# A two-layer gated cross-attention kernel: head norms summed in pairs, context probabilities transposed in pairs

## The chip, the cores and the metric

The kernel runs on one core of one Trainium2 chip. The metric is the device time of one execution in microseconds; the kernel before was timed three times: 1563.41, 1564.26 and 1566.52 us, median 1564.26 us.

## The reference, cut to what matters

```python
x = x + tanh(g_xattn[0]) * L0_xattn(layernorm(x), ctx, Wq, Wk, Wv, Wo, q_norm_w, k_norm_w)
x = x + tanh(g_ffn[0])   * L0_ffn(layernorm(x), router_weight, router_bias, expert_bias)
x = x + tanh(g_xattn[1]) * L1_xattn(layernorm(x), ctx, mask, Wq, Wk, Wv, Wo, q_norm_w, k_norm_w)
x = x + tanh(g_ffn[1])   * L1_ffn(layernorm(x), weight, bias)
# both attentions: 4 sequences of 256 tokens, width 512, 32 query heads in 8 groups, head size 128
q = rms_norm(x @ Wq);  k = rms_norm(kv @ Wk);  v = kv @ Wv          # rms_norm over the 128 of one head
probs = softmax(q @ k.T / sqrt(128));  out = (probs @ v) @ Wo
# layer 0: kv = the 64 context rows and the 256 tokens; layer 1: kv = the 64 context rows alone
```

All is float32. The part that the change touches most is `rms_norm` of the queries: for every token and head, the sum of the squares of 128 projected numbers.

## The kernel before

Every large product is made of three matmuls (`three`, L272 to L276: low by high, high by low, high by high part); each operand lies in SBUF as a `hi` and a `lo` tile, of type fp32r in the rows.

**Order of the work.** Both attentions run in units, 8 per head group and 64 per layer. A unit is one sequence with two of the group's four heads; a *slot* is one step of a software pipeline, written out by hand for each engine (`slot(g, s)`, s from 0 to 7), with six groups in a hardware loop. Each engine runs its list strictly in order and they meet in counting semaphores. In slot s TensorE (PE) holds, for layer 0: half the scores of unit u, the transposes of unit u-1's probabilities, the projection of a later query half-head k = u+4, the transposes of the context probabilities, the other half of the scores, the output projection of unit u-3, the values of unit u-1, the sums of squares of k, and key and value projections for the next group (two in an even slot, one in slots 3 and 7, none in slots 1 and 5). Six fill slots (g = -1) project the first queries and keys.

**The query norm before** (`query_sums`, `query_var`, `query_norm_pool`). The projection leaves a half-head transposed in a PSUM bank: 128 rows are the 128 numbers of a head, 512 columns are tokens. ScalarE (ACT) copies it (L620, L1002) and squares it into `sq` (L622, L1004); VectorE (DVE) then writes the low half (L705, L1090). PE makes the sum over the 128 partitions with four matmuls against a column of ones, `sq` as the stationary operand, one output column each (L485, L855); they stand at the end of the slot. VectorE scales them (L667, L1041) and GpSimd (POOL) takes the power -1/2 of four columns (L291). This is done once per slot.

**Context blocks in layer 0.** GpSimd multiplies the probabilities by 1/sum (L392) in three steps: a copy of the 64 context columns, the 256 token columns, the 64 context columns again. So a 128-column block with the context twice is transposed for each of four (head, query tile) pairs (L448, j = 2), copied and split like the others, and multiplied with `vc_top` (context values over zeros) and `vc_both` (high values over low values; L463, L464).

**Banks.** In layer 0 the sums use `o_bank[s % 2]`, which also holds the values; in layer 1 the upper columns of `t_bank[s % 2]`.

**Layer 1** has 64 keys per unit. A slot there: scores (L874), in slots 3 and 7 a key projection and in slot 6 the value projection of the context, the query projection, transposes (L922), `vw` = values times output weights (three matmuls into `o_bank[0]`, split by L1028 and L1107), the output (`d_bank`), and the sums.

## Time and profile before

| | us |
|---|---|
| median of the three timed runs | 1564.26 |
| profiled execution: its own time | 1564.27 |
| profiled execution: span | 1562.5 |
| PE busy | 1439.8 (92%) |
| PE weight loads busy | 1225.6 (78%) |
| VectorE busy | 988.0 (63%) |
| GpSimd busy | 822.7 (53%) |
| ScalarE busy | 750.2 (48%) |

The profiled execution has 1.8 us outside its span. Its stages by the page's slices: preparation up to about 60 us, attention of layer 0 up to about 890, the router layer up to about 985, attention of layer 1 up to about 1490, the last layer to the end. The chain of work that ended last lies on PE for 82% of the span and on VectorE for 10%. Matmuls overlap: a matmul's own duration (some 400 ns for 512 columns) is longer than the distance from its start to the next one's start, and that distance is what a matmul costs.

### The profile page before, as it was taken

To read this page: it belongs to the slowest core of one execution; us is meant where nothing else is said; L and a number is where in the kernel's file an instruction comes from. 1 tells how busy PE (TensorE), PEld (TensorE's weight loads), DVE (VectorE), ACT (ScalarE), POOL (GpSimd) and SP (SyncE) were. 2 spreads that over 40 slices of the span, in tenths; PEclk is the share of its full clock that TensorE was granted. 3 is DMA by queue.
4 is the path that set the end of the run, shared out by engine and by line. 5 is a ranking of instruction groups with operands and counts; after the bars stand their busy time and mean duration, and the time that the engine had idled before them with its cause. 6 is when DMAs were issued, how large, how long until landed. Compare 5 with 4: busy or idle time off the path is not lost.

```text
span 1562.5 us, 26992 instructions
## 1 busy us (share of the span) xinstructions
PE 1439.8 (92%) x8198; PEld 1225.6 (78%) x8200; DVE 988.0 (63%) x2325; ACT 750.2 (48%) x2041; POOL 822.7 (53%) x975
## 2 busy tenths in 40 slices
PE   6999999999999999999999773899999999999836
PEld 5878888888888888888888641788888888888722
DVE  5355555555565555555555569477777777777777
ACT  3454555555554555554555421455555555555410
POOL 5475574664654754755645236365555555555133
PEclk9999999999999999999999996899999999999865
DMA  3010010100100100101100011011110210210001
GB/s 116 8 54 15 14 42 15 34 27 7 47 20 0 54 13 0 54 13 34 34 14 1 1 48 40 28 48 42 48 47 27 60 40 27 63 38 21 1 0 54
DMA packets 27381, 48.69 MB, mean 31 GB/s; under 512 B 3841, under 2 KB 3969, under 8 KB 27330
## 3 DMA queue, kind: packets, MB, share of 16 engines
q1 hardware_dynamic: 27330, 48.06, 9.8%
q8 instruction: 27, 0.44, 0.1%
q14 instruction: 24, 0.20, 0.0%
HBM read 45.95 MB, written 2.10 MB: 31 GB/s over the span
## 4 chain that ended last, share of the span: by engine, by line
PE 82%; DVE 10%; ACT 3%; POOL 2%; issue 2%; DMA 1%; SPq 0%; ACTq 0%; DVEq 0%; POOLq 0%
PE q_bank L274 9%; PE q_bank L276 9%; PE q_bank L275 9%; PE d_bank L274 6%; PE d_bank L276 6%; PE d_bank L275 6%; PE t_bank L448 5%; PE s_bank L874 4%; PE t_bank L855 3%; PE o_bank L274 3%; PE o_bank L276 3%; PE o_bank L275 3%; PE o_bank L485 3%; PE s_bank L274 2%; PE s_bank L276 2%; PE s_bank L275 2%
## 5 line engine op out<-in xcount | busy, mean ns | idle before, releaser
L392 POOL TENSOR_TENSOR probs<-probs,rs 128x256 f32<-128x256 f32 (+1 forms) x192 | 194.3, 1040 | 354.6 <-DVE rs L730 354.6
L591 ACT ACTIVATE probs<-s_bank,nb,rq 128x320 f32<-128x320 f32 x256 | 156.4, 617 | 149.0 <-DVE nb L687 148.9
L274 PE MATMUL q_bank<-xT_lo,wq_hi 128*128 128x512 f32 x480 | 201.8, 420 | 2.7 <-DVE vc_both L755 2.0
L291 POOL TENSOR_TENSOR rq<-rq_var,mhalf 128x4 f32<-128x4 f32 x128 | 130.1, 1016 | 125.7 <-DVE rq_var L1041 119.1
L275 PE MATMUL q_bank<-xT_hi,wq_lo 128*128 128x512 f32 x480 | 192.7, 402 | 0.0
L276 PE MATMUL q_bank<-xT_hi,wq_hi 128*128 128x512 f32 x480 | 192.5, 401 | 0.0
L601 ACT CAST pT_hi<-t_bank 128x512 fp32r<-128x512 f32 x192 | 107.3, 593 | 61.1 <-PE t_bank L448 61.1
L696 DVE TENSOR_TENSOR pT_lo<-t_bank,pT_hi 128x512 fp32r<-128x512 f32 x192 | 125.7, 681 | 12.1 <-ACT pT_hi L601 12.0
L448 PE MATMUL t_bank<-ident,probs 128*128 128x128 f32 x768 | 106.7, 276 | 13.7 <-POOL probs L392 8.4
L705 DVE TENSOR_TENSOR qT_lo<-q_bank,qT_hi 128x512 fp32r<-128x512 f32 x60 | 41.5, 692 | 114.7 <-ACT sq L622 114.7
L683 DVE TENSOR_REDUCE nmx<-s_bank 128x1 f32<-128x320 f32 x256 | 112.8, 482 | 0.9
L1107 DVE TENSOR_TENSOR vw_lo<-o_bank,vw_hi 64x512 fp32r<-64x512 f32 x128 | 88.2, 689 | 39.8 <-ACT vw_hi L1028 39.0
L274 PEld LDWEIGHTS q_bank<-xT_lo,wq_hi 128*128 128x128 f32 x480 | 93.0, 194 | 23.3 <-DVE vc_both L755 4.8
L276 PEld LDWEIGHTS q_bank<-xT_hi,wq_hi 128*128 128x128 f32 x480 | 92.1, 192 | 22.5
L448 PEld LDWEIGHTS t_bank<-ident,probs 128*128 128x128 f32 x768 | 89.5, 142 | 24.1 <-POOL probs L392 10.8
L275 PEld LDWEIGHTS q_bank<-xT_hi,wq_lo 128*128 128x128 f32 x480 | 92.6, 193 | 17.0
L274 PE MATMUL d_bank<-wo_lo,oT_hi 128*128 128x512 f32 x256 | 101.5, 396 | 2.6 <-DVE oT_lo L736 1.5
L736 DVE TENSOR_TENSOR oT_lo<-o_bank,oT_hi 128x512 fp32r<-128x512 f32 x64 | 44.3, 692 | 92.1 <-ACT oT_hi L632 92.1
L276 PE MATMUL d_bank<-wo_hi,oT_hi 128*128 128x512 f32 x256 | 100.8, 394 | 0.0
L275 PE MATMUL d_bank<-wo_hi,oT_lo 128*128 128x512 f32 x256 | 100.7, 393 | 0.0
L833 POOL TENSOR_TENSOR pn<-pn,rs 128x256 f32<-128x256 f32 x64 | 39.2, 613 | 115.6 <-DVE rs L1098 115.6
L1002 ACT CAST qT_hi<-q_bank 128x512 fp32r<-128x512 f32 x60 | 35.5, 591 | 134.4 <-PE q_bank L276 134.4
(278 smaller groups left out, 4201.4 us busy)
## 6 DMA issues: line engine op xcount, KB each, us to landing
raw_a<-in_wq SPq DMA_DIRECT2D x64, 256.0 KB, 2.6
raw_a<-in_wkv SPq DMA_DIRECT2D x32, 256.0 KB, 2.7
raw_o<-in_wo SPq DMA_DIRECT2D x32, 256.0 KB, 2.8
raw_o<-in_wo SPq DMA_DIRECT2D x8, 512.0 KB, 3.5
raw_a<-in_wo SPq DMA_DIRECT2D x8, 512.0 KB, 3.5
xs<-in_x SPq DMA_DIRECT2D x8, 256.0 KB, 4.9
out<-xs SPq DMA_DIRECT2D x8, 256.0 KB, 2.0
rows_in<-in_fw SPq DMA_DIRECT2D x1, 1024.0 KB, 5.4
```

Of the source, the lines that this page charges most:

```text
L274: pe.matmul(dst, lhs[0], rhs[1], start=start, stop=False)
L275: pe.matmul(dst, lhs[1], rhs[0], start=False, stop=False)
L276: return pe.matmul(dst, lhs[0], rhs[0], start=False, stop=stop)
L291: pool.tensor_tensor(rq[:, s % 4, half * 4:half * 4 + 4], rq_var[:, s % 2, :], mhalf[:, 0:4], ALU.pow).then_inc(L.rq_ready, 1)
L392: return pool.tensor_tensor(dst, src, r.unsqueeze(2).to_broadcast([P, 4, n]), ALU.mult)
L448: mm = pe.transpose(t_bank[(par * KT + j) % 2][:, c * P:(c + 1) * P], probs[:, par, c, j * P:(j + 1) * P], ident[:, :])
L591: act.activation(probs[:, par, j, 0:320], s_bank[j % 2][:, 0:320], ACT.Exp, bias=nb[:, par, j:j + 1], scale=rq[:, head, tile:tile + 1], ac ...
L601: act.copy(pT[0][:, j, :], t_bank[(pv * KT + j) % 2][:, :])\
L683: dve.tensor_reduce(nmx[:, par, j:j + 1], s_bank[j % 2][:, 0:320], AX.X, ALU.max, negate=True)\
L696: dve.tensor_tensor(pT[1][:, j, :], t_bank[(pv * KT + j) % 2][:, :], pT[0][:, j, :].bitcast(F32), ALU.subtract).then_inc(L.t_lo, 1)
L874: mm = pe.matmul(s_bank[par][:, j * P:(j + 1) * P], q[:, 2 * hp + (pos + b) % 2, tok:tok + P], kT1[:, b, :, :].rearrange("p a k -> p (a k) ...
L1107: ins = dve.tensor_tensor(lo, o_bank[0][rows, :], hi.bitcast(F32), ALU.subtract)
```

## The change

Query norm, both layers. ScalarE squares a half-head in two instructions of 64 partitions: rows 0 to 63 and rows 64 to 127 land on the same 64 partitions of `sq`, one beside the other. The head of an even slot takes partitions 0 to 63, that of the odd slot behind it 64 to 127. GpSimd adds the two blocks once per pair (`query_fold_pool`). Four matmuls against `pair_ones` (two columns, each one for 64 partitions) give the sums of both heads; VectorE and GpSimd then scale and take the power of eight columns at once. In layer 0 this stands at the end of odd slots, in layer 1 in the even slot behind them, right after the query projection.

Context blocks, layer 0. GpSimd writes the scaled context columns of the two heads side by side into `pctx` (no copy, the large step goes first). Two transposes instead of four give a block with head 0 on partitions 0 to 63 and head 1 on 64 to 127, 256 columns. ScalarE and VectorE put high values on the upper and low values on the lower 64 partitions of one tile `pc`, in two instructions of 64x256 each. The value matmuls read `pc` twice, against `vc_lo` (low context values over zeros) and `vc_dup` (high values twice).

The constants grow by `pair_ones` (three small memsets on GpSimd). The diff, cut to its core (renamed constants, declarations and the removed bodies of the old `query_sums` and `query_var` left out; `three` and the slots are above):

```diff
         def query_norm_pool(pool, L, g, s):
 
-            for s in delayed(g, s):
-                k = g * SLOTS + s + 4
-                if exists(k, UNITS):
-                    half = (s // 4 + 1) % 2
-                    pool.wait_ge(L.ssq_var, k + 1)
-                    pool.tensor_tensor(rq[:, s % 4, half * 4:half * 4 + 4], rq_var[:, s % 2, :], mhalf[:, 0:4],
-                                       ALU.pow).then_inc(L.rq_ready, 1)
+            p = query_pair(g, s)
+            if s % 2 and exists(p, PAIRS_Q):
+                half, head = (s // 4 + 1) % 2, s % 4 - 1
+                pool.wait_ge(L.ssq_var, p + 1)
+                pool.tensor_tensor(rq[:, head:head + 2, half * 4:half * 4 + 4], rq_var[:, :, :].rearrange("p t h -> p h t"),
+                                   mhalf[:, :].rearrange("p (h t) -> p h t", h=2), ALU.pow).then_inc(L.rq_ready, 1)
...
+        def query_fold_pool(pool, L, g, s):
+
+            k = g * SLOTS + s + 4
+            if s % 2 and exists(k, UNITS):
+                pool.wait_ge(L.sq_done, k + 1)
+                pool.tensor_tensor(sq[:, 0, :], sq[:, 0, :], sq[:, 1, :], ALU.add).then_inc(L.sq_sum, 1)
+
+        def query_square(act, L, g, s):
+
+            k, pos = g * SLOTS + s + 4, s % 2
+            if pos == 0:
+                wait(act, L.ssq_mm, query_pair(g, s))
+            for r in range(2):
+                ins = act.activation(sq[pos * 64:pos * 64 + 64, r, :], query_bank(g, s)[r * 64:r * 64 + 64, :], ACT.Square)
+            ins.then_inc(L.sq_done, 1)
+
+        def query_sums(pe, L, g, s, dst):
+
+            p = query_pair(g, s)
+            pe.wait_ge(L.sq_sum, p + 1)
+            wait(pe, L.ssq_var, p)
+            for i in range(4):
+                mm = pe.matmul(dst[:, 2 * i:2 * i + 2], sq[:, 0, i * P:(i + 1) * P], pair_ones[:, :], start=True, stop=True)
+            mm.then_inc(L.ssq_mm, 1)
...
+        def query_var(dve, L, g, s, src):
+
+            p = query_pair(g, s)
+            dve.wait_ge(L.ssq_mm, p + 1)
+            wait(dve, L.rq_ready, p)
+            dve.tensor_scalar(rq_var[:, :, :].rearrange("p t h -> p (t h)"), src, 1.0 / HD, L.eps, ALU.mult, ALU.add)\
+                .then_inc(L.ssq_var, 1)
...
+                query_fold_pool(pool, L, g, s)
...
-                    scaled(p4[:, :, 320:384], p4[:, :, 256:320], 64).then_inc(L.dup_done, 1)
                     scaled(p4[:, :, 0:256], p4[:, :, 0:256], 256).then_inc(L.pn_ready, 1)
-                    pool.wait_ge(L.dup_done, u + 1)
-                    scaled(p4[:, :, 256:320], p4[:, :, 256:320], 64).then_inc(L.pc_ready, 1)
+                    pool.tensor_tensor(pctx[:, par, :, :, :].rearrange("p q h k -> p h q k"),
+                                       p4[:, :, 256:320].rearrange("p (h q) k -> p h q k", h=2),
+                                       r.rearrange("p (h q) -> p h q", h=2).unsqueeze(3).to_broadcast([P, 2, 2, CTX]),
+                                       ALU.mult).then_inc(L.pc_ready, 1)
...
-                    for c in range(4):
-                        mm = pe.transpose(t_bank[(par * KT + j) % 2][:, c * P:(c + 1) * P],
-                                          probs[:, par, c, j * P:(j + 1) * P], ident[:, :])
+                    bank = t_bank[(par * KT + j) % 2]
+                    if j < 2:
+                        for c in range(4):
+                            mm = pe.transpose(bank[:, c * P:(c + 1) * P], probs[:, par, c, j * P:(j + 1) * P],
+                                              ident[:, :])
+                    else:
+                        for qt in range(2):
+                            mm = pe.transpose(bank[:, qt * P:(qt + 1) * P],
+                                              pctx[:, par, qt, :, :].rearrange("p h k -> p (h k)"), ident[:, :])
...
-                pe.matmul(dst, vc_both[:, b, :], pT[0][:, 2, :], start=False, stop=True).then_inc(L.pv_mm, 1)
+                pe.matmul(dst, vc_lo[:, b, :], pc[:, :], start=False, stop=False)
+                pe.matmul(dst, vc_dup[:, b, :], pc[:, :], start=False, stop=True).then_inc(L.pv_mm, 1)
 
             def project_q(g, k, s):
...
-                    if not even:
+                    if even:
+                        wait(pe, L.ssq_var, query_pair(g, s - 1) + 1, PAIRS_Q)
+                    else:
                         wait(pe, L.kt_lo, n, NB)
                     values(v, s, kv_need)
...
-                    query_sums(g, k, s)
+                if not even and exists(k, UNITS):
+                    wait(pe, L.o_lo, g * SLOTS + (s - 1))
+                    query_sums(pe, L, g, s, o_bank[1])
                 if exists(n, NB):
...
-                        act.copy(pT[0][:, j, :], t_bank[(pv * KT + j) % 2][:, :])\
-                            .then_inc(L.t_hi, 1)
+                        bank = t_bank[(pv * KT + j) % 2]
+                        if j < 2:
+                            act.copy(pT[0][:, j, :], bank[:, :]).then_inc(L.t_hi, 1)
+                        else:
+                            for h in range(2):
+                                ins = act.copy(pc[0:CTX, h * SEQ:(h + 1) * SEQ], bank[h * CTX:(h + 1) * CTX, 0:SEQ])
+                            ins.then_inc(L.t_hi, 1)
...
-                    act.activation(sq[:, :], query_bank(g, s)[:, :], ACT.Square).then_inc(L.sq_done, 1)
+                    query_square(act, L, g, s)
...
-                        dve.tensor_tensor(pT[1][:, j, :], t_bank[(pv * KT + j) % 2][:, :],
-                                          pT[0][:, j, :].bitcast(F32), ALU.subtract).then_inc(L.t_lo, 1)
+                        bank = t_bank[(pv * KT + j) % 2]
+                        if j < 2:
+                            dve.tensor_tensor(pT[1][:, j, :], bank[:, :], pT[0][:, j, :].bitcast(F32), ALU.subtract)\
+                                .then_inc(L.t_lo, 1)
+                        else:
+                            for h in range(2):
+                                cols_h = slice(h * SEQ, (h + 1) * SEQ)
+                                ins = dve.tensor_tensor(pc[CTX:P, cols_h], bank[h * CTX:(h + 1) * CTX, 0:SEQ],
+                                                        pc[0:CTX, cols_h].bitcast(F32), ALU.subtract)
+                            ins.then_inc(L.t_lo, 1)
...
+                    query_var(dve, L, g, s, o_bank[1][:, 0:8])
                 if exists(n, NB):
...
+                            top = vc_dup[0:CTX, bn, :].bitcast(F32)
+                            dve.tensor_copy(vc_dup[CTX:P, bn, :], top)
+                            dve.tensor_tensor(vc_lo[0:CTX, bn, :], vc_raw[:, bn % 2, :], top, ALU.subtract)\
                                 .then_inc(L.kv_free, 1)
             run_slots(dve, slot)
...
+                query_norm_pool(pool, L, g, s - 1)
                 if exists(u, UNITS):
...
-                        query_sums(g, k - 1, s - 1)
+                if s % 2 == 0 and exists(query_pair(g, s - 1), PAIRS_Q):
+                    wait(pe, L.t_lo, u - 1)
+                    query_sums(pe, L, g, s - 1, t_bank[0][:, 256:264])
...
+                    if s % 2:
+                        wait(pe, L.ssq_var, query_pair(g, s - 2) + 1, PAIRS_Q)
```

How the instructions stand on GpSimd in layer 0 from the end of a slot 0 on (k_norm is the key norm of slot 0, probs and pctx the scaling of slot 1, rq the power, wkv the weights of the next group), before:

```order
L404 TENSOR_TENSOR kvar<-kss,epst 128x1
L407 TENSOR_TENSOR rk<-kvar,mhalf 128x1
L412 TENSOR_TENSOR k_norm<-k_raw,rk 128x128
L392 TENSOR_TENSOR probs<-probs,rs 128x4x64
L392 TENSOR_TENSOR probs<-probs,rs 128x4x256
L392 TENSOR_TENSOR probs<-probs,rs 128x4x64
L291 TENSOR_TENSOR rq<-rq_var,mhalf 128x4
L342 TENSOR_TENSOR wkv_hi<-raw_a,ones 128x4x128
```

and now:

```order
L441 TENSOR_TENSOR kvar<-kss,epst 128x1
L444 TENSOR_TENSOR rk<-kvar,mhalf 128x1
L449 TENSOR_TENSOR k_norm<-k_raw,rk 128x128
L301 TENSOR_TENSOR sq<-sq 128x512
L428 TENSOR_TENSOR probs<-probs,rs 128x4x256
L430 TENSOR_TENSOR pctx<-probs,rs 128x2x2x64
L293 TENSOR_TENSOR rq<-rq_var,mhalf 128x2x4
L377 TENSOR_TENSOR wkv_hi<-raw_a,ones 128x4x128
```

The small probs step ahead of the large one is gone and the add (sq) stands ahead of it instead; the power behind them has eight columns.

PE at the end of an even slot (slot 2) of layer 0, where the values (o_bank) end and the key and value projections begin, before:

```order
L276 MATMUL o_bank<-pT_hi,vx_hi 128x512
L463 MATMUL o_bank<-pT_lo,vc_top 128x512
L464 MATMUL o_bank<-pT_hi,vc_both 128x512
L485 MATMUL o_bank<-ones,sq 128x1 x4
L274 MATMUL q_bank<-wkv_lo,xT_hi 128x256
L275 MATMUL q_bank<-wkv_hi,xT_lo 128x256
```

and now:

```order
L279 MATMUL o_bank<-pT_hi,vx_hi 128x512
L506 MATMUL o_bank<-pc,vc_lo 128x512
L507 MATMUL o_bank<-pc,vc_dup 128x512
L277 MATMUL q_bank<-wkv_lo,xT_hi 128x256
L278 MATMUL q_bank<-wkv_hi,xT_lo 128x256
```

The sums are gone here; behind the values of odd slots there are still four.

PE in layer 1 behind the query projection of slot 0, before:

```order
L275 MATMUL q_bank<-xT_hi,wq_lo 128x512
L276 MATMUL q_bank<-xT_hi,wq_hi 128x512
L174 REGISTER_ALU
L922 MATMUL t_bank<-ident,pn 128x128 x2
L930 REGISTER_ALU
L931 ISA
L174 REGISTER_ALU
L274 MATMUL o_bank<-wo_lo,vT_hi 128x512
```

and now:

```order
L278 MATMUL q_bank<-xT_hi,wq_lo 128x512
L279 MATMUL q_bank<-xT_hi,wq_hi 128x512
L315 ISA
L177 REGISTER_ALU
L318 MATMUL t_bank<-pair_ones,sq 128x2 x4
L177 REGISTER_ALU
L942 MATMUL t_bank<-ident,pn 128x128 x2
L950 REGISTER_ALU
L177 REGISTER_ALU
L277 MATMUL o_bank<-wo_lo,vT_hi 128x512
```

The sums of the pair before stand ahead of the transposes (the names without operands are register and wait instructions); they are gone from the end of every slot.

## Rows read from the trace of the kernel before

**Rows 1.** Busy time by stretch: engines with instructions, granted clock, DMA share, GB/s.

```profile
110.00:790.00 680.00, 678.09 (x4055) 597.72 (x4054) 384.71 (x897) 355.15 (x981) 390.18 (x488) 1.00 0.08 25
920.00:1480.00 560.00, 517.87 (x2885) 433.95 (x2886) 418.50 (x1051) 281.71 (x756) 292.42 (x318) 0.94 0.13 40
1121.00:1124.30 3.30, 3.30 (x11) 2.72 (x11) 3.19 (x9) 0.49 (x3) 1.88 (x2) 0.50 0.00 0
```

**Rows 2.** Timeline, PE, slot 1 of layer 0: start us, us, instruction.

```profile
504.36 0.60 PE L448 MATMUL t_bank<-ident,probs 128*128 128x128 f32 x4
504.72 0.39 PE L274 MATMUL s_bank<-kT_lo,qT_hi 128*128 128x320 f32 x1
...
510.31 0.95 PE L485 MATMUL o_bank<-ones,sq 128*128 128x1 f32 x8
511.12 0.40 PE L274 MATMUL s_bank<-kT_lo,qT_hi 128*128 128x320 f32 x1
```

**Rows 3.** Timeline, PE, layer 1.

```profile
1102.25 0.95 PE L855 MATMUL t_bank<-ones,sq 128*128 128x1 f32 x8
...
1109.13 0.95 PE L855 MATMUL t_bank<-ones,sq 128*128 128x1 f32 x8
1109.95 0.31 PE L874 MATMUL s_bank<-kT,qT_hi 128*128 128x128 f32 x1
...
1115.09 0.38 PE L922 MATMUL t_bank<-ident,pn 128*128 128x128 f32 x2
1115.22 0.48 PE L274 MATMUL o_bank<-wo_lo,vT_hi 128*128 128x512 f32 x1
```

**Rows 4.** Timeline, ScalarE, GpSimd and PE, slots 1 and 2 of layer 0.

```profile
505.04 0.60 ACT L622 ACTIVATE sq<-q_bank 128x512 f32<-128x512 f32 x1
...
509.59 3.04 POOL L392 TENSOR_TENSOR probs<-probs,rs 128x256 f32<-128x256 f32 x3 [7.63 <-DVE rs L730]
...
512.18 0.20 PEld L448 LDWEIGHTS t_bank<-ident,probs 128*128 128x128 f32 x2 [0.20 <-issue]
...
521.70 3.04 POOL L392 TENSOR_TENSOR probs<-probs,rs 128x256 f32<-128x256 f32 x3 [0.27 <-DVE rs L730]
...
526.80 0.27 PE L448 MATMUL t_bank<-ident,probs 128*128 128x128 f32 x1
```

**Rows 5.** Waits, 110 to 790 us: who for whom, total us, times, longest.

```profile
PEld t_bank L448 <- issue: 2.3, 12, 0.2
```

**Rows 6.** Groups by line and form, 920 to 1480 us: busy us, mean ns, idle before.

```profile
L1028 ACT CAST vw_hi<-o_bank 64x512 fp32r<-64x512 f32 x126 | 73.3, 581 | 0.7
L1103 DVE TENSOR_TENSOR pT_lo<-t_bank,pT_hi 128x256 fp32r<-128x256 f32 x61 | 24.0, 394 | 0.0
```

**Rows 7.** The same for GpSimd, 110 to 790 us.

```profile
L392 POOL TENSOR_TENSOR probs<-probs,rs 128x1024 f32<-128x1024 f32 x50 | 94.7, 1894 | 0.0
L291 POOL TENSOR_TENSOR rq<-rq_var,mhalf 128x4 f32<-128x4 f32 x50 | 51.3, 1027 | 0.0
L344 POOL TENSOR_TENSOR wq_lo<-raw_a,wq_hi 128x512 fp32r<-128x512 f32 x27 | 35.0, 1296 | 2.1
```

**Rows 8.** One line, L687, 110 to 790 us: duration ns min/median/max.

```profile
L687 DVE TENSOR_TENSOR nb<-nmx,rq x102: 160/161/1027, 110.2 to 789.5; 128x2 f32<-128x2 f32 x102
```

**Rows 9.** Timeline, ScalarE, layer 1: the copy of each group's first scores, three groups.

```profile
1068.31 0.37 ACT L972 COPY sc<-s_bank 128x256 f32<-128x256 f32 x1 [0.25 <-PE s_bank L874]
...
1376.59 0.37 ACT L972 COPY sc<-s_bank 128x256 f32<-128x256 f32 x1 [0.23 <-PE s_bank L874]
...
1436.60 0.37 ACT L972 COPY sc<-s_bank 128x256 f32<-128x256 f32 x1 [0.17 <-PE s_bank L874]
```

**Rows 10.** Waits, 920 to 1480 us.

```profile
PE t_bank L855 <- ACT sq L1004: 4.2, 10, 0.5
```

**Rows 11.** Timeline, ScalarE, layer 1: exponentials of two neighbouring slots.

```profile
1188.49 1.05 ACT L1009 ACTIVATE pn<-sc,nmx 128x64 f32<-128x64 f32 x4
...
1195.52 0.59 ACT L1009 ACTIVATE pn<-sc,nmx 128x64 f32<-128x64 f32 x2
```

More of the change, by code:

```diff
@@ L845, in attn1_pe @@
             misc = o_bank[1]
-            def query_sums(g, k, s):
-                if not exists(k, UNITS):
-                    return
-                pe.wait_ge(L.sq_done, k + 1)
-                wait(pe, L.t_lo, g * SLOTS + s - 1)
-                wait(pe, L.ssq_var, k - 1)
-                for i in range(4):
-                    mm = pe.matmul(t_bank[s % 2][:, 256 + i:257 + i], sq[:, i * P:(i + 1) * P], ones[:, :],
-                                   start=True, stop=True)
-                mm.then_inc(L.ssq_mm, 1)
             def slot(g, s):
```

106 lines of the change are left out of this document (33 added, 73 removed).

## The prediction

> **What bounds the kernel now.** I read the busy time by stretch first [rows 1]. In the attention of layer 0 (110 to 790 us) PE is busy for 678.1 of 680 us, the other engines for 355 to 390 us, and the granted clock is 1.00 (its 2.4 GHz level). So there each microsecond taken from PE counts, as long as no new wait comes in. From 920 to 1480 us, mostly the attention of layer 1, PE is busy for 517.9 of 560 us, VectorE for 418.5, and the mean granted clock is 0.94: the bound is PE too, with less room. Next come timelines, because a matmul's duration says little: only the distance from start to start is its cost [rows 2, 3]. Last I followed the one wait that PE has in layer 0 [rows 4, 5] and those of layer 1 [rows 10].
>
> Durations are of the profiled execution, 1564.27 us (span 1562.5 and 1.8 outside), as good as the median of 1564.26; I count down from 1564.3.
>
> **PE, sums of squares.** Four matmuls take from 510.31 to 511.12, 0.81 us, in layer 0 [rows 2], and from 1109.13 to 1109.95, 0.82 us, in layer 1 [rows 3]: 0.2 us each, though they stream one column. Two columns instead of one should not show in that. Each layer had 64 such blocks and keeps 32. Two of the 32 removed lie in the fill, where PE waits for others. In layer 0 the first matmul behind them looks a little late too (0.40 us long, in layer 1 0.31); I add 0.04, a guess: 30 x 0.85 = 25.5 us. In layer 1 I leave out two more for the first slots, where units still lack their output part and PE has less to do: 28 x 0.82 = 23.0 us.
>
> The Trainium skill ("TensorE: Matmul & The Clock Gate", section "LDWEIGHTS (loading the stationary operand)") puts a weight load at columns / 1.2 ns, which for 128 columns is 107 ns; the trace has about 200 ns for such a matmul with its load. By the page four would take 0.43 us and the two savings would be half as large.
>
> **PE, transposes of the context block.** Four take 0.36 us from their start to the next matmul [rows 2], two take 0.13 us in layer 1 [rows 3]. So two fewer save 0.23 us in each of the 63 units of layer 0 that stand in the stream: 14.5 us. The value matmuls keep their number and form.
>
> **ScalarE, the second square.** Today one square takes 0.60 us [rows 4]. Form 64x512 takes 581 ns [rows 6], no less than 128x512: half the partitions saves nothing, so a slot gains one instruction of about 0.6 us. With overlap between neighbours it may cost less; I keep 0.5 to 0.6 and take 0.6. ScalarE has 680 - 355 us free in layer 0 [rows 1], so only its place in a chain counts. The copies of the context block, two of 256 columns for one of 512, lie beside VectorE's split of the query and cost nothing on the path; if that cover went, 0.1 us. VectorE's own pair costs 2 x 394 ns [rows 6] where one of 512 columns stood; a fixed part of about 0.1 us is paid twice: +0.1 us.
>
> **The chain that already binds in layer 0.** In slots 1 and 5, which have no key or value projection, PE reaches the next transposes at about 511.98 and waits 0.20 us until 512.18 [rows 4]; that wait stands 12 times, 2.3 us, in 110 to 790 us, two per group [rows 5]. Its chain: query projected, ScalarE copies and squares it (505.04), VectorE splits it and the context block and takes the maxima, ScalarE's exponentials, 1/sum, GpSimd from 509.59, the small step and then the large one of 1.89 us, and a small one, 3.04 us in all, so (3.04 - 1.89) / 2 = 0.6 us for a small one [rows 4, 7]. In the changed kernel the chain gets +0.6 (second square) and +0.1 (VectorE's pair) and -0.6 (the small step ahead of the large one is gone): +0.1. PE comes 0.23 us sooner, so its wait goes from 0.2 to about 0.5 us: 15 x 0.3 = 4.5 us given back. Bounds: 15 x 0.2 = 3 if the square costs 0.5, 15 x 0.6 = 9 if all pieces cost full length without overlap. After the other slots there is room: in slot 2 GpSimd's large step ends at 521.70 + 3.04 - 0.6 = 524.1 and PE comes for it at 526.80 [rows 4], 2.7 us, of which the change takes 0.85 + 0.23 from PE's side and 0.1 from the other.
>
> **GpSimd.** The added fold has two full operands of 512 elements, like L344: 1.3 us per pair [rows 7]. The power had 4 columns in 1.03 us twice [rows 7] and now has 8 once, between 1.0 and 2.1 us; I take 1.6. A small step of 0.6 us per unit goes. The sum per pair in layer 0 is 1.3 - 0.5 - 1.2, below nothing. The fold waits for the odd slot's square (about 506.2 in slot 1) and ends by 507.6, before 1/sum is there for GpSimd at 509.59; the large step, queued behind it, loses nothing. PE's sums come at 510.31. So the fold costs nothing, unless it falls over something that needs GpSimd (a rival below).
>
> **Layer 1, the moved sums.** PE now sums a pair after the next slot's projection. The waits for the square at the slot's end, 10 times, 4.2 us [rows 10], go. What is late next is ScalarE and VectorE: from one slot's exponentials (1188.49) to the next one's (1195.52) there are 7.03 us in a slot with a weight copy in the loop [rows 11], in which ScalarE and VectorE pass work to each other with hardly a pause; without the copy (0.5 us) 6.5 us. PE's plain slot, 1109.13 - 1102.25 = 6.9 us [rows 3], falls to 6.1 where it is odd and stays 6.9 where it is even, mean 6.5. A quiet group of eight takes 60.0 us [rows 9], so 60.0 - 8 x 6.9 = 4.8 us in it are key and value projections of the context. With 8 x 6.5 + 4.8 = 56.8 PE stays the bound of a group, against 4 x 7.03 + 4 x 6.5 = 54.1 of the loop, but its lead shrinks in slots 4 to 7. A new wait is added besides: in an even slot the square waits until the pair before is summed, which is now behind the projection that the square itself reads. ScalarE's copy (0.6 us) covers most of the sums (0.8); the wait is 0.4 us, and behind it on ScalarE are the exponentials, for which VectorE waits. I give 0.7 us a group for all of this, 7 groups: 5 us back. Bounds: 0 and, when no slot catches up, the rival below.
>
> **Layer 1, the clock.** A group takes (1436.60 - 1068.31) / 6 = 61.4 us from 1068 on, the last quiet one 1436.60 - 1376.59 = 60.0 [rows 9]. The excess over 6 groups, 368.3 - 360.1 = 8.2 us, is waits and stretches like 1121.0 to 1124.3, with a granted clock of 0.50 [rows 1], its 1.2 GHz level. It came right after a wait, four sums, eight score matmuls and twelve key matmuls of 128 columns: thin work. The change takes the wait and the sums out of that row of thin work. I count 8 us as gained; bounds 0 and 12.
>
> **Small things.** Three memsets at the start lie under the input's load. The fill gets up to six squares more, 0 to 3 us; I take 0.5.
>
> **Sum.** Layer 0: 25.5 + 14.5 - 4.5 = 35.5. Layer 1: 23.0 + 8 - 5 = 26.0. Fill -0.5. Together 61.0 us: 1564.3 - 61.0 = 1503.3, forecast 1503 us, 3.9% less.
>
> **Rivals.**
> *Layer 1 becomes a loop of ScalarE and VectorE.* If no slot can catch up what another lost, a group costs 54.1 + 4.8 = 58.9 us instead of 56.8: 7 x 2.1 = 15 us back in place of 5, so 1513. For it: the 7.03 us loop [rows 11] is longer than PE's new slot. Against it: the key and value projections leave other engines time. Chance 0.2.
>
> *GpSimd blocks VectorE in layer 0.* The 128x2 product of L687, 160 ns at best, took up to 1027 ns [rows 8]; it has two SBUF inputs, and long ones lie beside running GpSimd steps. It stands in the binding chain of slots 1 and 5. If the fold fell over it, up to 1.0 us x 15 = 15 us: 1518. Against it: the product stands ahead of the two exponentials (0.6 us each) that end in GpSimd's start at 509.59, so near 508, and moves to about 508.7; the fold ends at 507.6. Chance 0.08. The Trainium skill ("SBUF — State Buffer", section "Who interferes with whom") says just this: a VectorE instruction with two SBUF inputs contends with a GpSimd instruction that reads SBUF, and whoever is second fully blocks. By it the fold, a new reader, is dangerous just there; the trace agrees on the long ones.
>
> *More than forecast.* The relief of the clock is 12 us and the layer-1 loop costs nothing: 1503 - 9 = 1494, and with the smaller square price 1492. Chance 0.13.
>
> *Slower: PE's clock falls at each new wait.* In layer 0 the wait of 0.5 us stands after four sums and eight score matmuls and before eight transposes, and layer 1 gets waits in its even slots. A stretch at 0.50 like the one of 3.3 us costs 1.65 us. From 37 such falls on the 61 us are gone; with one per slot pair in both layers (62) the time is 1503 + 102 = 1605. Against it: the 12 waits of today leave the clock at 1.00 [rows 1, 5]. Chance 0.04.
>
> *The removed sums were not a cost,* because something else holds each slot: the time stays within 0.2% (3 us, about what a measurement of this kernel can tell from no change). With 678.1 of 680 us busy [rows 1] that leaves 0.02.
>
> **Chances.** Forecast 0.53, within about 1496 to 1509. Faster: 0.53 + 0.2 + 0.08 + 0.13 = 0.94; same 0.02; slower 0.04. The range reaches over both middle rivals: 1491 to 1520.
>
> **What will show it.** PE in layer 0: four sums per pair, still 0.8 us; two context transposes before each second score half; a group of eight slots shorter by 4 x 0.85 + 8 x 0.23 - 2 x 0.3 = 4.6 us. Slots 1 and 5: the wait before the transposes at 0.4 to 0.6 us. Layer 1: quiet group at 57 to 58 us, no or few waits at the sums, granted clock nearer to 1. Wrong it would be with squares of 64 partitions well over 0.6 us, fold over 1.5 us or beside a long L687 product, PE waits for VectorE's query split in layer 1, or a lower granted clock in layer 0.

## The result, and the profile after

The changed kernel takes 1525.97 us (median of 4 runs, 1520.42 to 1526.86), the kernel before beside it 1563.84 us (4 runs). The ratio is 0.9748, 95% interval 0.9722 to 0.9775. Forecast were 1503 us and a range of 1491 to 1520: the direction was right, the gain is 38 us and not 61.

Where the spans of the two profiled executions (1562.5 and 1524.2 us) differ, divided by four instructions that both have (the first and the last 1/sum of layer 0, the first and the last copy of scores of layer 1):

| stretch | before | after | difference | forecast |
|---|---|---|---|---|
| up to the first 1/sum of layer 0 (fill) | 64.3 | 73.7 | +9.4 | +0.5 |
| first to last 1/sum of layer 0 | 835.9 | 816.6 | -19.3 | -35.5 |
| layer 0 to layer 1 | 109.0 | 109.3 | +0.3 | 0 |
| layer 1 | 475.7 | 445.7 | -30.0 | -26.0 |
| the rest | 77.6 | 78.9 | +1.3 | 0 |

Layer 1 gave a little more than forecast. The 22 us that are missing lie in layer 0: 9 in its fill and 16 in its stream, less 4 from layer 1; 1.5 are elsewhere.

Busy time by stretch in the changed kernel, the answer to [rows 1] (stretch, its length, busy us of PE, PE's weight loads, VectorE, ScalarE and GpSimd, granted clock, DMA share, GB/s):

```profile
110.00:790.00 680.00, 664.11 (x3848) 576.89 (x3847) 403.22 (x943) 401.44 (x1107) 394.52 (x453) 1.00 0.08 26
920.00:1480.00 560.00, 497.35 (x2652) 408.74 (x2650) 428.46 (x1058) 338.81 (x832) 325.56 (x321) 0.93 0.12 37
```

PE idled 2 us of 680 in layer 0 before, now 16. Who it waits for there (before, the 12 waits of 0.2 us of [rows 5] and 12 of the weight loads, up to 0.4 us, for vc_both):

```profile
PEld t_bank L487 <- issue: 12.4, 12, 1.0
PE t_bank L487 <- POOL probs L428: 10.0, 13, 0.8
PEld d_bank L277 <- POOL wo_lo L401: 7.3, 14, 0.7
PEld q_bank L277 <- DVE vc_lo L784: 6.2, 12, 0.6
```

(PEld is PE's weight loads. The lines of PE and of PEld tell of the same pauses; they are not to be added.) The timeline of all engines in slot 1 of layer 0, for [rows 2, 4]:

```profile
500.80 0.38 PE L491 MATMUL t_bank<-ident,pctx 128*128 128x128 f32 x2
500.94 0.39 PE L277 MATMUL s_bank<-kT_lo,qT_hi 128*128 128x320 f32 x1
501.00 0.59 ACT L653 CAST qT_hi<-q_bank 128x512 fp32r<-128x512 f32 x1 [0.92 <-PE q_bank L279]
501.61 1.20 ACT L309 ACTIVATE sq<-q_bank 64x512 f32<-64x512 f32 x2
502.84 0.75 ACT L634 CAST pc<-t_bank 64x256 fp32r<-64x256 f32 x2
502.84 0.69 DVE L736 TENSOR_TENSOR qT_lo<-q_bank,qT_hi 128x512 fp32r<-128x512 f32 x1 [2.86 <-ACT sq L309]
503.62 0.86 DVE L726 TENSOR_TENSOR pc<-t_bank,pc 64x256 fp32r<-64x256 f32 x2
504.51 0.89 DVE L706 TENSOR_REDUCE nmx<-s_bank 128x1 f32<-128x320 f32 x2
506.55 0.95 PE L318 MATMUL o_bank<-pair_ones,sq 128*128 128x2 f32 x8
507.23 1.90 POOL L428 TENSOR_TENSOR probs<-probs,rs 128x1024 f32<-128x1024 f32 x1 [3.04 <-DVE rs L759]
507.36 0.40 PE L277 MATMUL s_bank<-kT_lo,qT_hi 128*128 128x320 f32 x1
509.26 1.09 PE L487 MATMUL t_bank<-ident,probs 128*128 128x128 f32 x8 [0.77 <-POOL probs L428]
```

Read the starts. Two transposes take 500.94 - 500.80 = 0.14 us (before 0.36). The sums take 507.36 - 506.55 = 0.81 us, as before, now with two columns. From the first scores to the next transposes stand 509.26 - 507.36 = 1.90 us, where 0.88 are work: PE waits 1.0 us for GpSimd's probabilities (before 0.2). The chain from the query's copy to GpSimd's start takes 507.23 - 501.00 = 6.23 us, before 5.03 (504.56 to 509.59). It grew by 1.2 us: 0.7 at the squares (the split starts 1.84 us after the copy starts, before 1.12), 0.2 at ScalarE's two copies (pc is split 0.78 us after the query's split starts, before 0.61), 0.3 at VectorE's two halves (the maxima come 0.89 us after, before 0.59).

### The profile page after: what moved, and what is told of

It reads as the page before. It is cut to its first block, busy times and chain, and to the rows that moved or that the text cites. A ratio compares the mean times of both kernels' runs of the same rounds, so it can differ in the third digit from the quotient of the medians.

```text
span 1524.2 us, 25661 instructions
## 1 busy us (share of the span) xinstructions
PE 1376.0 (90%) x7558; PEld 1151.4 (76%) x7560; DVE 991.1 (65%) x2325; ACT 853.3 (56%) x2233; POOL 842.9 (55%) x914
## 4 chain that ended last, share of the span: by engine, by line
PE 63%; DVE 11%; ACT 8%; POOL 7%; issue 6%; DMA 1%; DVEq 0%; ACTq 0%; SPq 0%; POOLq 0%
PE q_bank L277 8%; PE q_bank L279 8%; PE q_bank L278 7%; PE d_bank L277 5%; PE d_bank L279 5%; PE d_bank L278 5%; PE s_bank L892 3%; POOL probs L428 3%; PE o_bank L277 3%; PE o_bank L279 3%; PE o_bank L278 3%; PE t_bank L487 2%; ACT sq L309 2%; ACT probs L619 2%; PE t_bank L318 2%
## 5 line engine op out<-in xcount | busy, mean ns | idle before, releaser
L428 POOL TENSOR_TENSOR probs<-probs,rs 128x1024 f32<-128x1024 f32 x64 | 121.3, 1895 | 278.5 <-DVE rs L759 278.5
L293 POOL TENSOR_TENSOR rq<-rq_var,mhalf 128x8 f32<-128x8 f32 x64 | 106.5, 1663 | 115.3 <-DVE rq_var L326 115.3
L309 ACT ACTIVATE sq<-q_bank 64x512 f32<-64x512 f32 x240 | 142.5, 594 | 7.5 <-PE t_bank L318 4.6
L301 POOL TENSOR_TENSOR sq<-sq 128x512 f32<-128x512 f32 x64 | 82.7, 1292 | 81.0 <-ACT sq L309 80.2
L631 ACT CAST pT_hi<-t_bank 128x512 fp32r<-128x512 f32 x128 | 68.9, 591 | 68.7 <-PE t_bank L487 68.7
L1026 ACT ACTIVATE pn<-sc,nmx 128x64 f32<-128x64 f32 x256 | 68.1, 337 | 45.9 <-DVE nmx L1071 45.7
L721 DVE TENSOR_TENSOR pT_lo<-t_bank,pT_hi 128x512 fp32r<-128x512 f32 x128 | 82.4, 685 | 7.4 <-ACT pT_hi L631 7.4
L277 PE MATMUL s_bank<-kT_lo,qT_hi 128*128 128x320 f32 x256 | 86.5, 338 | 0.0
L487 PE MATMUL t_bank<-ident,probs 128*128 128x128 f32 x512 | 67.6, 275 | 19.0 <-POOL probs L428 19.0
```

The costliest lines, as they stand in the source:

```text
L277: pe.matmul(dst, lhs[0], rhs[1], start=start, stop=False)
L293: pool.tensor_tensor(rq[:, head:head + 2, half * 4:half * 4 + 4], rq_var[:, :, :].rearrange("p t h -> p h t"), mhalf[:, :].rearrange("p (h ...
L301: pool.tensor_tensor(sq[:, 0, :], sq[:, 0, :], sq[:, 1, :], ALU.add).then_inc(L.sq_sum, 1)
L309: ins = act.activation(sq[pos * 64:pos * 64 + 64, r, :], query_bank(g, s)[r * 64:r * 64 + 64, :], ACT.Square)
L428: return pool.tensor_tensor(dst, src, r.unsqueeze(2).to_broadcast([P, 4, n]), ALU.mult)
L487: mm = pe.transpose(bank[:, c * P:(c + 1) * P], probs[:, par, c, j * P:(j + 1) * P], ident[:, :])
```

## The experiments

Each median is of four runs (five for e9, e10 and e12), the ratio is to runs of the kernel before beside them, and the stretches are of the one profiled execution. "Group" is the mean of six groups of eight slots in layer 0 (forecast: 107.9 - 4.6 = 103.2). Two stretches that no edit was meant to touch, from the last 1/sum of layer 0 to layer 1 and behind layer 1, came out at 107.7 to 112.0 us and at 75.0 to 78.9 us in these profiles. So some us between two whole spans say nothing, while the length of a group repeats to 0.1 us where its waits do:

| kernel | median us | ratio to before, 95% | first 1/sum | group | layer 1 |
|---|---|---|---|---|---|
| before | | | 64.3 | 107.9 | 475.7 |
| changed | 1526.0 | 0.972-0.978 | 73.7 | 105.6 | 445.7 |
| e1 context pair alone | 1557.3 | 0.992-0.996 | 64.4 | 107.1 | 475.3 |
| e2 = e1 + folded squares in layer 1 | 1526.4 | 0.973-0.977 | 65.3 | 107.2 | 445.7 |
| e3 squares behind context copies | 1506.6 | 0.961-0.964 | 75.6 | 103.4 | 445.7 |
| e4 fill's sums later | 1512.7 | 0.965-0.968 | 62.6 | 105.0 | 445.7 |
| e5 nb with scalar operand | 1524.6 | 0.973-0.976 | 74.3 | 106.1 | 445.6 |
| e6 wo ahead of keys' norms | 1526.7 | 0.974-0.978 | 73.7 | 106.0 | 444.2 |
| e7 second square left out | 1493.4 | 0.954-0.957 | 70.6 | 103.6 | 434.7 |
| e8 = e3 + e4 + e5 + e6 | 1499.9 | 0.957-0.961 | 63.6 | 103.9 | 444.1 |
| e9 = e3 + e4 | 1494.8 | 0.954-0.959 | 63.2 | 103.4 | 445.6 |
| e10 = e3 + e4 + e5 | 1491.9 | 0.952-0.956 | 63.8 | 102.7 | 445.8 |
| e11 fold left out | 1523.6 | 0.970-0.975 | 68.9 | 105.9 | 445.8 |
| e12 = e9 + exponentials first | 1494.9 | 0.954-0.958 | 64.4 | 103.4 | 445.4 |
| e13 = e1 + nb with scalar operand | 1553.0 | 0.989-0.994 | 64.8 | 106.8 | 474.1 |
| e14 keys' norms behind wo | 1525.0 | 0.971-0.978 | 73.9 | 105.3 | 445.7 |

### The two edits apart (e1, e2)

e1 is the kernel before with the hunks of the context block only; e2 is the changed kernel whose layer 0 has the old `query_sums`, one square of 128x512 and the power per unit.

> The kernel before with the paired context block alone; squares and sums as before in both layers. Theory (removed PE work counts, and the context edit is not what lengthened the chain): 2 transposes less, 0.22 us x 8 per group of eight slots; the chain of slots 1 and 5 gets +0.5 (two half copies and two half splits) and -0.6 (small GpSimd step), so PE's wait there stays near 0.2 us. A group of layer 0 at 106.1 us instead of 107.9, in all -14 us: 1550 us. Rival (the context pair is what lengthens the chain): slots 1 and 5 wait as in the changed kernel, 0.8 us more each, 12 us back: 1562 us.

> The changed kernel with the folded squares in layer 1 only; layer 0 has the paired context block but squares and sums as before. Theory: layer 1 keeps its -30 us, layer 0 loses the gain of its sums in the stream (106.1 instead of 105.5 us per group, 5 us), but its fill gets back 9 us: 1526 - 4 to 6 = 1520 to 1522 us, faster than the changed kernel. Rival (the folded squares pay in layer 0 as forecast, 4 sums of 0.85 us per group): 1540 us or more.

e1 gained 8 us, not 14: a group is 0.7 us shorter, though the transposes give 8 x 0.22 = 1.76. Its PE waits 0.55 to 0.8 us for wo_lo in slot 3 of every group; slots 1 and 5 wait only 0.04 us longer than before. e2 shows that layer 1 owes its whole gain to the folded squares (475.3 to 445.7 us), and that in layer 0 they are worth 107.2 - 105.6 = 1.6 us a group, most of which the fill (65.3 against 73.7 us) eats: the times of e2 and of the changed kernel can't be told apart.

### The chain of the squares (e3, e7)

```diff
# e3: ScalarE, layer 0 (and VectorE's split waits for q_hi, not sq_done;
# PE's waits for q_lo also wait for sq_done)
-                    query_square(act, L, g, s)
...
                 t_high([2])
+                if exists(k, UNITS):
+                    act.wait_ge(L.q_lo, k + 1)
+                    query_square(act, L, g, s)
                 exps([2, 3])
# e7: both layers (the fold adds the first half to itself)
-            for r in range(2):
+            for r in range(1):
```

> The changed kernel; in layer 0 ScalarE squares after its two copies of the context block instead of before, and VectorE splits the query without waiting for the squares (it waits for ScalarE's copy; the squares wait for the split). Theory (the two squares of 0.6 us in the chain from query to 1/sum are what PE waits for): the chain gets 1.2 us shorter, PE's waits of 0.83 us in slots 1 and 5 and most of the 1.0 us in slot 3 go, 12 to 18 us: 1508 to 1514 us. Rival (GpSimd blocks VectorE): the fold now falls on the product nb of slot 1, which then takes up to 1.0 us instead of 0.16, and half of it is lost: about 1520 us. Rival (the chain is not what PE waits for): 1526 us.

> The changed kernel with the second square of each head left out in both layers (half of the sum of squares is missing; the fold adds the first half to itself). Theory (a 64x512 square costs 0.6 us and stands in the chain that PE waits for in slots 1 and 5 of layer 0): PE's step from scores to transposes there falls from 1.90 to 1.30 us, 0.6 x 2 per group and part of the 1.2 us of slot 3; in layer 0 10 to 14 us, in layer 1 0 to 2: 1512 to 1516 us. Rival (price of the square hidden, the wait comes from the context copies): 1524 to 1526 us.

e3 took 19.4 us off (1526.0 to 1506.6), and 2.2 us off a group; the group is then what was forecast. Timeline of e3, slot 1:

```profile
495.80 0.75 ACT L637 CAST pc<-t_bank 64x256 fp32r<-64x256 f32 x2
495.94 0.69 DVE L741 TENSOR_TENSOR qT_lo<-q_bank,qT_hi 128x512 fp32r<-128x512 f32 x1 [1.63 <-ACT qT_hi L656]
496.66 0.86 DVE L731 TENSOR_TENSOR pc<-t_bank,pc 64x256 fp32r<-64x256 f32 x2
496.66 1.20 ACT L309 ACTIVATE sq<-q_bank 64x512 f32<-64x512 f32 x2
497.94 1.30 POOL L301 TENSOR_TENSOR sq<-sq 128x512 f32<-128x512 f32 x1 [5.19 <-ACT sq L309]
498.47 0.77 DVE L715 TENSOR_TENSOR nb<-nmx,rq 128x2 f32<-128x2 f32 x1
```

The squares now lie beside VectorE's work, where ScalarE idled. The rival is seen too: nb takes 0.77 us instead of 0.16 and ends when GpSimd's fold ends (499.24). It costs half of the shortened chain, and what is left of PE's wait is 0.4 us; e3's waits have no line for wo_lo any more:

```profile
PEld q_bank L277 <- DVE vc_lo L789: 6.4, 12, 0.6
PEld t_bank L488 <- issue: 4.5, 12, 0.4
```

e7, which computes only half of each sum of squares, confirms the chain by size: PE's step of 1.90 us in slots 1 and 5 shrinks (its wait there to 0.4 us), a group by 2.0 us. It also shows what the expectation missed: layer 1 is 11.0 us shorter. With one square PE runs there almost without a pause (waits of 1.2 us in six groups), 55.7 us a group against 56.9, so that is PE's own length.

### The fill (e4, e11)

PE in the fill of the changed kernel, and the stretch from 40 to 50 us there (busy time as above):

```profile
43.49 1.38 PE L318 MATMUL o_bank<-pair_ones,sq 128*128 128x2 f32 x8 [3.23 <-POOL sq L301]
59.82 0.83 PE L318 MATMUL o_bank<-pair_ones,sq 128*128 128x2 f32 x6 [3.23 <-POOL sq L301]
```

```profile
40.00:50.00 10.00, 6.76 (x23) 5.25 (x22) 1.36 (x4) 2.06 (x4) 4.60 (x4) 0.70 0.08 26
```

In a stream slot PE has an output and the values between a projection and its sums. In the fill it has neither; so it stands through copy, two squares and fold. The kernel before put a unit's sums behind the next slot's projection there; the change dropped that.

```diff
# e4: PE, layer 0, fill only (first(g, s): slots 5 to 7 of the fill and slot 0 of group 0);
# VectorE's query_var and GpSimd's power move with it
                     project_q(g, k, s)
+                    if first(g, s) and s % 2 == 0:
+                        query_sums(pe, L, *((-1, 7) if s == 0 else (g, s - 1)), o_bank[1])
...
-                if not even and exists(k, UNITS):
+                if not even and exists(k, UNITS) and not first(g, s):
# e11: GpSimd's addition out in both layers
-                pool.tensor_tensor(sq[:, 0, :], sq[:, 0, :], sq[:, 1, :], ALU.add).then_inc(L.sq_sum, 1)
```

> The changed kernel; in the fill of layer 0 the sums of a pair stand behind the next slot's query projection (and its power one slot later), as they did in the kernel before. Theory: PE's two waits of 3.2 us for the fold go, and with them part of the time at the granted clock of 0.50 to 0.66 behind them: first 1/sum at 64 to 67 us instead of 73.7, 1517 to 1520 us. Rival (the fill is late for another reason, for example ScalarE's six more squares): 1525 us.

> The changed kernel without GpSimd's addition in both layers (PE sums only the first half of each head's squares). Theory (the fold is off the path in the stream; it stands in it in the fill, 1.3 us in each of two waits): 1526 - 3 = 1523 us, groups of layer 0 within 0.3 us. Rival (GpSimd's order makes wo_lo late in slot 3, and the blocked products are the fold's doing): groups of layer 0 shorter by 1 us, 1516 us.

e4 took 13.3 us off, twice the two waits. The first 1/sum comes at 62.6 instead of 73.7 us. Of the waits for the fold one of 0.45 us is left, and the clock that had fallen behind the long waits is back:

```profile
42.93 1.05 PE L327 MATMUL o_bank<-pair_ones,sq 128*128 128x2 f32 x8 [0.45 <-POOL sq L310]
```

```profile
40.00:50.00 10.00, 9.55 (x59) 8.19 (x58) 3.80 (x10) 5.13 (x14) 6.04 (x9) 1.00 0.08 27
```

Not all of the 13.3 us is the fill. The first group of slots takes 3.6 us back (108.1 for 104.5 us), and the later ones are 0.6 us shorter because a product (next section) is blocked in one group of six and not in four, which is luck of the new timing. On the kernel e3, where the group is 103.4 us with and without it, the same edit is worth 11.8 us (e9).

e11: without the fold the fill is 4.8 us shorter, groups of layer 0 are not (105.9, the length of the changed kernel's longer groups). So in the stream the fold's own cost does not show, though it too blocks a product nb (in slot 3, 0.77 us in four groups of six).

### The blocked product and wo_lo (e5, e6, e13, e14)

Slots 2 and 3 of the changed kernel, timeline of GpSimd, VectorE and PE:

```profile
517.82 1.30 POOL L379 TENSOR_TENSOR wq_lo<-raw_a,wq_hi 128x512 fp32r<-128x512 f32 x1
517.90 1.22 DVE L710 TENSOR_TENSOR nb<-nmx,rq 128x2 f32<-128x2 f32 x1
...
529.54 0.50 PE L277 MATMUL d_bank<-wo_lo,oT_hi 128*128 128x512 f32 x1 [0.28 <-POOL wo_lo L401]
...
530.79 0.50 PE L277 MATMUL d_bank<-wo_lo,oT_hi 128*128 128x512 f32 x1 [0.28 <-POOL wo_lo L401]
```

nb, the product of the maxima with the query norm, starts 0.08 us after a weight step of GpSimd and ends with it (519.12). In four groups of six it falls so; 1/sum of slot 2 is then a microsecond late, GpSimd's list with it, and the output of slot 3 takes 1.1 us more than its 2.79, in the other two 0.2.

```diff
# e5, e13: two products with a scalar operand
-                    dve.tensor_tensor(nb[:, par, js[0]:js[0] + 2], nmx[:, par, js[0]:js[0] + 2],
-                                      rq[:, head, 2 * b:2 * b + 2], ALU.mult).then_inc(L.nb_ready, 1)
+                    for qt in range(2):
+                        j = js[0] + qt
+                        ins = dve.tensor_scalar(nb[:, par, j:j + 1], nmx[:, par, j:j + 1],
+                                                rq[:, head, 2 * b + qt:2 * b + qt + 1], None, ALU.mult)
# e6: GpSimd, slot 2: piece_o(g, 0), piece_o(g, 1) ahead of the keys' norms (before, behind them)
# e14: GpSimd, the norms of slot 2's two keys behind piece_o(g, 3) of slot 3
```

> The changed kernel; in layer 0 VectorE makes nb in two products of one column with rq as the scalar operand (one SBUF tensor input) instead of one of two columns with two SBUF tensor inputs. Theory (a VectorE product with two SBUF tensor inputs stands still until GpSimd's running instruction ends; in slot 2 this costs up to 1.1 us in four groups of six, and PE then waits for the next slot's transposes and wo_lo): no nb over 0.3 us, all groups of layer 0 at 104.9 instead of 104.8 or 105.95 us, 4 to 6 us: 1520 to 1522 us. Rival (two instructions are dearer than one in every chain): 1528 us. Rival (the scalar operand is blocked as well): nb sums as long as before, 1526 us.

> The changed kernel; GpSimd splits the first two heads of wo in slot 2 of layer 0 before the keys' norms instead of behind them. Theory: PE's waits for wo_lo in slot 3 (0.2 us in two groups of six, 1.2 us in four) go, since the split then ends 1.9 us sooner: 4 to 6 us, 1520 to 1522 us. Rival (PE then waits the same time at the next transposes, since GpSimd's probabilities are late by the same nb): 1526 us.

> The kernel of e1_ctx_only (paired context block alone) with nb in two products with a scalar operand. Theory (the context edit gave 0.7 instead of 1.8 us a group because its shorter GpSimd chain lets nb of slot 2 fall on GpSimd's weight step, 1.0 to 1.3 us, which makes wo_lo late for PE in slot 3, 0.55 to 0.8 us): that wait goes, two short products cost 0.17 us in the binding chains of slots 1 and 5; a group at 106.4 to 106.7 instead of 107.1 us, 1552 to 1555 us against 1557. Rival (wo_lo is late by the sum of GpSimd's work, not by nb): group and time as e1_ctx_only, 1557 us.

> The changed kernel; in layer 0 GpSimd makes the norms of the two keys of slot 2 behind all four splits of wo (slot 3) instead of ahead of them; they are wanted in slot 4. Theory (in e6_wo_first the norms still stood ahead of the last two heads of wo, and all of GpSimd's work ahead of those is what counts): PE's wait for wo_lo in slot 3 goes, 0.2 to 1.2 us a group, 4 to 6 us: 1520 to 1522 us. Rival (PE only reaches the next wait sooner, since GpSimd's probabilities and the pair's power are as late): 1525 to 1526 us.

e5 removed the blocking for good, here nb of layer 0 in e5 (duration ns min/median/max; before [rows 8]: up to 1027, changed kernel: up to 1268):

```profile
L712 DVE TENSOR_SCALAR nb<-nmx,rq x206: 202/210/216, 112.5 to 788.7; 128x1 f32<-128x1 f32 x103
```

The time did not follow (1524.6): two products cost 0.17 us more in the chain of slots 1 and 5, where PE waits in full, and wo_lo is still 0.3 us late. Where the clock stayed at 1.00 a group took 105.4 us; in two of the six it fell (below), which makes the 106.1 of the table. The profiled execution was the slowest of the four, 1530.35 us. e6 was worse for wo_lo: the output of slot 3 takes 1.2 us more than its 2.79 in every group, not in four of six. The norms still stood ahead of the last two of the four splits, so GpSimd had the same work ahead of them, and the first two now waited for ScalarE's copy. e14, which moves the norms behind all four, takes this wait away, and PE waits for the sums instead, since GpSimd's fold comes behind the norms. Its waits, 160 to 780 us, have no line for wo_lo but have these:

```profile
PEld t_bank L493 <- issue: 12.6, 13, 1.0
...
PEld o_bank L318 <- issue: 4.7, 6, 0.8
```

A group is then 105.3 us. So the wait for wo_lo stood for GpSimd's whole list being late in slot 3: e14 took it away and put another wait for GpSimd in its place, and only in e3, where GpSimd starts scaling the probabilities sooner, are both gone. e13 shows the blocked product on the kernel e1, where the chain was not long: the wait for wo_lo is gone, a group is 0.35 us shorter, after the two dearer products have taken back 0.36 us of it in slots 1 and 5 (their step is 1.29 instead of 1.11 us). The median is 4.3 us lower, but the intervals of e1 and e13 overlap and e13's profiled execution was its slowest, so the times do not settle it. Its waits, 160 to 780 us:

```profile
PEld q_bank L275 <- DVE vc_lo L779: 6.0, 12, 0.5
PEld t_bank L452 <- issue: 5.0, 12, 0.4
```

### Together (e8, e9, e10, e12)

e12 is e9 with one block moved: in slot 6 of layer 1 ScalarE's exponentials stand ahead of its copies of vT, its query copy and its squares.

> The changed kernel with four edits, all in layer 0: squares behind the context copies, fill's sums one slot later, nb in two products with a scalar operand, wo split ahead of the keys' norms. Theory (the first two add up, the others are worth little once PE no longer waits): 1526 - 19.4 - 13.3 = 1493 us, with nb not blocked by the fold 1490 us. Rival (both took away the same wait or the same stretch of slow clock): 1500 us or more.

> The changed kernel with only the two edits of layer 0 that gained: squares behind the context copies, and the fill's sums one slot later. Theory (they touch different stretches and add up; the wo split ahead of the keys' norms cost the four-edit kernel 1.0 us a group in slot 3, which shows as a step of 13.97 instead of 12.95 us): 1526 - 19.4 - 13.3 = 1493 us, group of layer 0 at 103.4 us. Rival (they share a gain): 1498 us or more.

> The kernel of e9_two with nb in two products with a scalar operand. Theory: the fold and the weight steps of GpSimd block the one product by 0.6 to 0.9 us five times a group, but PE hardly waits there any more, and two products cost 0.17 us more in each of 16 chains a group: within 3 us of e9_two, 1490 to 1494 us. Rival (what is left of PE's waits, 0.4 us in slots 1 and 5, comes from the blocked product): 1486 to 1488 us.

> The kernel of e9_two; in slot 6 of each group of layer 1 ScalarE takes the exponentials first, ahead of the copies of vT, the copy of the query and its two squares (as it is they start 2.3 us after their maximum is there). Theory (PE's wait of 0.5 us at the next slot's transposes, and smaller ones behind it, come from that chain): a group of layer 1 at 56.3 to 56.5 instead of 56.98 us, 4 to 5 us less than e9_two: 1488 us. Rival (the loop of ScalarE and VectorE sets the group, whatever the order in one slot): as e9_two, 1493 us.

e3 and e4 add up in e9: 1494.8 us. e6's order was the fault in e8: slot 3 has its 1.2 us back in each group, and e10, which is e8 without e6's edit, is 8.0 us faster with a group 1.2 us shorter. e10 has the shortest group and the lowest median, 1491.9 us, 0.9538 of before (0.9518 to 0.9557); its interval overlaps that of e9, so the 3 us between them are seen in the profile (0.7 us a group) and not settled by the times. What is gone is the wait that the fold's block of nb had left: the step of slots 1 and 5 is 0.97 us instead of 1.25, so the mechanism of e10's rival came, with less time than it said. Its waits in layer 0 are for vc_lo alone:

```profile
PEld q_bank L277 <- DVE vc_lo L805: 5.7, 11, 0.6
```

e12 gained nothing: a group of layer 1 stayed at 56.8 us. So the order of this one slot is not what holds layer 1.

## Why the prediction was off

**PE's own work: right.** Sums 0.81 us, with the matmul behind them 0.87; transposes 0.22 us (forecast 0.85 and 0.23). By PE's steps a group of layer 0 lost 4 x 0.87 + 8 x 0.22 = 5.2 us of work, as forecast. What failed is what was given back.

One reading beside it was wrong and changed nothing: that the trace has about 200 ns where the page has 107 ns for a weight load. [rows 2] counts eight instructions (x8) for the four matmuls, each of the eight has a weight load of its own, and in the trace the loads start 0.11 us apart. That agrees with the figure of the Trainium skill ("TensorE: Matmul & The Clock Gate", section "LDWEIGHTS (loading the stationary operand)"), 107 ns for 128 columns. The forecast rightly took the 0.81 us of the trace. And PE did have a second wait in layer 0 before, for vc_both (4.8 us by its weight loads); as vc_lo it is 6.2 us.

**"Its wait goes from 0.2 to about 0.5 us": it went to 1.0.** This is the step that missed the stream: 15 x 0.8 = 12 us were given back, not 4.5. The chain up to GpSimd's start grew by 1.2 us, not 0.7. The second square was priced rightly, 0.6 us. Wrong were "The copies of the context block ... cost nothing on the path", since VectorE's split of the query, their cover, is itself shorter (0.69) than the two copies (0.75), and VectorE's pair at 0.1 us (it costs 0.3), and 0.1 us between copy and squares. The upper bound of 0.6 us, "if all pieces cost full length", was not one. e3 took 1.2 us out of the chain and the group was 103.4 us, the forecast length; e7 took one square out and got 103.6.

**"After the other slots there is room": only for the transposes.** The 2.7 us in slot 2 were measured to PE's next transposes. Behind GpSimd's large step the splits of wo follow, and PE comes for them in slot 3. Nowhere did the prediction list what is queued behind the large step. Price 0.2 to 1.1 us a group, 6 us in seven groups; with the 7.5 us above that is most of the 16 us missing in the stream. Even the kernel with the context pair alone has this wait.

**The rival "GpSimd blocks VectorE" happened, at another place.** Its worked place (slot 1, the fold) was clear in the changed kernel, as the prediction said: the fold ended before nb. But in slot 2 nb came to lie under a weight step, and in slot 3 under the fold, which costs nothing (e11). Alone it is worth 0.7 us a group (e1 and e13, with the dearer products counted back). The Trainium skill ("SBUF — State Buffer", section "Who interferes with whom") has the rule for it: of two instructions that want the shared port, the second stands still until the first is through. The trace agrees where GpSimd adds, subtracts or multiplies tensors: each long nb ends with GpSimd's instruction, to 0.03 us. It does not agree beside GpSimd's powers, which read SBUF too and block nothing (last section).

**Fill: +9.4 us, forecast +0.5.** The largest single miss. "The fill gets up to six squares more" named the squares and not the place of the sums. In the fill they moved from behind the next projection to directly behind the pair's own, and the wait was 3.2 us twice; slow clock behind it made the rest. e4 gave back 11 us of the fill, and 12 to 13 us of the time (e9, e4). The order of PE's instructions showed that move before any run.

**Layer 1: 30.0 for 26.0, two errors that partly cancel.** Timelines of PE and ScalarE, the answer to [rows 3, 9]:

```profile
1285.40 0.95 PE L318 MATMUL t_bank<-pair_ones,sq 128*128 128x2 f32 x8
1286.21 0.41 PE L942 MATMUL t_bank<-ident,pn 128*128 128x128 f32 x2
```

```profile
1057.14 0.37 ACT L990 COPY sc<-s_bank 128x256 f32<-128x256 f32 x1
...
1341.49 0.37 ACT L990 COPY sc<-s_bank 128x256 f32<-128x256 f32 x1
```

(1341.49 - 1057.14) / 5 = 56.9 us a group, all alike, where quiet groups had 60.0 and the mean was 61.4. The forecast had 56.8 + 0.7 = 57.5; the 0.6 us between them, seven times, are the 4 us, and that the miss is so small is luck. Relief of the clock came in full: the granted clock of these groups is 1.00. PE's own group is 55.7 us (e7) instead of the 56.8 worked out; 8 x 0.08 us of that is that the scores too are shorter without sums ahead of them (0.84 for 0.92 us), the rest was not taken apart. What is added to it is 1.2 us and not 0.7: slots 4, 5 and 7 take 6.98 us and slots 0 to 2 6.47, the loop of the rival with its 7.03 and 6.5. ScalarE and VectorE, from one slot's exponentials to the next:

```profile
1181.28 1.07 ACT L1026 ACTIVATE pn<-sc,nmx 128x64 f32<-128x64 f32 x4 [0.67 <-DVE nmx L1071]
1182.64 1.18 ACT L1045 CAST vw_hi<-o_bank 64x512 fp32r<-64x512 f32 x2
1183.85 1.39 DVE L1115 TENSOR_TENSOR vw_lo<-o_bank,vw_hi 64x512 fp32r<-64x512 f32 x2 [0.52 <-ACT vw_hi L1045]
1187.29 0.42 DVE L1071 TENSOR_REDUCE nmx<-sc 128x4 f32<-128x256 f32 x1
1187.74 1.07 ACT L1026 ACTIVATE pn<-sc,nmx 128x64 f32<-128x64 f32 x4 [0.70 <-DVE nmx L1071]
```

ScalarE has no pause from 1181.28 to 1183.82, VectorE none from 1183.85 to 1187.71, and PE does not stand in between. ScalarE's copy of the scores waited for PE before [rows 9], now it does not. So the rival's mechanism is the one that sets the step of these slots; its 58.9 us were too many because it added 4.8 us of key and value projections in full, of which 3.1 show. PE's waits for the squares [rows 10] are gone; ScalarE's new wait for the sums is there, 0.2 us for the 0.4 of the forecast (1057 to 1398 us):

```profile
ACT pn L1026 <- DVE nmx L1071: 24.2, 36, 1.0
...
ACT sq L309 <- PE t_bank L318: 3.6, 18, 0.2
```

How the 1.2 us over PE's own length fall to single slots was not taken apart. The squares do not stand in the loop (ScalarE waits 0.7 us behind them), yet without the second one (e7) its step is 6.33 us. And one wait of PE in each group, 0.4 us in slot 7, is put down to GpSimd's split of wo (2.7 us in six groups), so not all of it need be ScalarE and VectorE.

## What to carry to other kernels

An instruction on a half-idle engine is free only where its chain has room: 0.6 us of square went into a chain that PE already waited for, and moving both squares behind the copies that VectorE needed sooner gave 2.2 us a group back. Follow a late engine's whole list, not only the step that the next wait names. And price the fill by itself: a wait that a full pipeline hides stands bare there, and here the clock fell behind it (0.70 over 10 us).
